# Two sub-layers of a four-layer decoder rewritten, each with one norm in place of two

**Trace summary.** The page is one execution under the profiler, slowest core; times in us unless marked ns, Lnnn a source line. Parts: engine busy times, 40 slices in busy tenths (PEclk is TensorE's granted clock), DMA queues, the critical chain, the costliest instruction groups (busy, mean ns, idle before and its releaser), DMA issues.

```text
span 408.0 us, 8933 instructions; the slowest of 8 cores (405.4 to 408.0 us)
## 1 busy us (share of the span) xinstructions
PE 365.8 (90%) x2982; PEld 254.8 (62%) x2982; DVE 174.0 (43%) x478; ACT 171.9 (42%) x392; POOL 32.2 (8%) x96
## 2 busy tenths in 40 slices
PE   1989998989998999998889889999999999888796
PEld 1777755667654476666557677877755476444574
DVE  1232383264366335921153232425266238665322
ACT  1545355363338332532641223216137434876231
POOL 0610100042011010000000000000010020100000
PEclk9999999999999999999999999789999999999999
DMA  7999930000000000000000000000000000000000
GB/s 180 321 288 206 346 132 2 2 2 2 0 2 2 2 0 2 2 2 0 2 1 2 0 2 2 0 2 1 2 1 2 2 2 2 2 2 4 1 2 13
DMA packets 4635, 15.65 MB, mean 38 GB/s; under 512 B 651, under 2 KB 2603, under 8 KB 3952
## 3 DMA queue, kind: packets, MB, share of 16 engines
q1 hardware_dynamic: 4592, 15.08, 13.0%
HBM read 14.95 MB, written 0.13 MB: 37 GB/s over the span
## 4 chain that ended last, share of the span: by engine, by line
PE 70%; DVE 11%; issue 8%; ACT 7%; DMA 1%; DVEq 1%; POOL 0%; ACTq 0%; SPq 0%; POOLq 0%
PE banks L363 12%; PE banks L450 7%; PE banks L744 4%; PE banks L634 4%; PE banks L544 3%; PE banks L375 3%; PE banks L758 2%; PE banks L779 2%; PE banks L368 2%; PE banks L627 2%; PE banks L1037 2%; PE banks L1090 2%; PE banks L1104 2%; DVE maxima L926 2%; DMA constants<-in_consts 1%
## 5 line engine op out<-in xcount | busy, mean ns | idle before, releaser
L363 PE MATMUL banks<-constants 128*128 128x256 bf16 x804 | 103.1, 278 | 0.4 <-ACT arena L1741 0.4
L363 PEld LDWEIGHTS banks<-constants 128*128 128x128 bf16 x804 | 79.3, 100 | 19.0 <-issue 3.3
L868 ACT ACTIVATE arena<-banks 128x512 f32<-128x512 f32 x80 | 44.8, 596 | 25.7 <-PE banks L661 21.9
L926 DVE TENSOR_REDUCE maxima<-banks 128x2 f32<-128x512 f32 x73 | 47.2, 686 | 16.7 <-PE banks L544 11.0
L544 PE MATMUL banks<-key_stacks,query_stacks 64*128 64x256 bf16 x192 | 34.4, 268 | 1.1 <-ACT query_stacks L513 0.8
L634 PE MATMUL banks<-query_stacks,key_stacks 64*128 64x256 bf16 x192 | 30.1, 266 | 4.6 <-ACT maxima_as_rows L853 2.5
L634 PEld LDWEIGHTS banks<-query_stacks,key_stacks 64*128 64x128 bf16 x192 | 14.3, 94 | 17.7 <-issue 17.4
L371 ACT ACTIVATE squared_tokens<-banks 128x256 f32<-128x256 f32 x14 | 5.4, 383 | 41.3 <-PE banks L368 41.3
L744 PE MATMUL banks<-arena,values_and_ones 128*32 128x256 f32 (+1 forms) x304 | 22.6, 381 | 0.0
L450 PE MATMUL banks<-query_parts,query_selectors 128*128 128x256 bf16 x144 | 20.6, 276 | 1.2 <-DVE query_parts L423 0.6
L513 ACT ACTIVATE query_stacks<-banks 128x512 bf16<-128x512 f32 (+1 forms) x26 | 13.4, 531 | 16.8 <-PE banks L450 16.4
(11 more groups left out here) (588 smaller groups left out, 621.0 us busy)
## 6 DMA issues: line engine op xcount, KB each, us to landing
weights<-in_w SPq DMA_DIRECT2D x2, 1378.0 KB, 28.9
weights<-in_w SPq DMA_DIRECT2D x1, 1636.0 KB, 20.3
weights<-in_w SPq DMA_DIRECT2D x1, 1635.5 KB, 14.6
alibi_offsets<-in_offsets SPq DMA_DIRECT2D x2, 512.0 KB
weights<-in_w SPq DMA_DIRECT2D x1, 962.0 KB, 25.8
weights<-in_w SPq DMA_DIRECT2D x1, 961.5 KB, 23.8
key_selectors<-in_kselect SPq DMA_DIRECT2D x1, 768.0 KB, 8.1
query_selectors<-in_qselect SPq DMA_DIRECT2D x1, 768.0 KB, 8.5
```

What stands on the lines that cost most here:

```text
L363: nc.tensor.matmul(PS[:, bank, 0:T], ONES16[:, 0:128], ONES16[:, 0:T], start=True, stop=True)
L868: nc.scalar.activation(PT[:, n % 8, :], turned_bank(n), ACT.Exp, scale=scale).then_inc(heads_raised, 1)
L926: last = nc.vector.tensor_reduce(top, source.rearrange("p (q k) -> p q k", q=TT), AX.X, ALU.max)
```

**Timings so far.**

| what | value |
|---|---|
| time, median of 3 (range) | 409.05 us (408.93 to 409.73) |
| the profiled execution: its time, its span on the slowest core | 409.51 us, 408.0 us |
| TensorE matmul busy | 365.8 us (90%) |
| VectorE busy | 174.0 us (43%) |
| ScalarE busy | 171.9 us (42%) |
| GpSimd busy | 32.2 us (8%) |
| the chain that ended last, by engine | PE 70%, DVE 11%, issue 8%, ACT 7%, DMA 1% |
| keep_warm matmuls (L363) | 804, 103.1 us, 12% of that chain |

**Task.**

```python
x = x + _L0_attn_ref(_layernorm(x), ...)      # the first sub-layer
...
x = x + _L1_ffn_ref(_layernorm(x), ...)       # the sixth
...
def _layernorm(x, axis=-1, eps=1e-05):
    m = jnp.mean(x, axis=axis, keepdims=True)
    v = jnp.var(x, axis=axis, keepdims=True)
    return (x - m) / jnp.sqrt(v + eps)

def _L0_attn_ref(x, hawk_norm_gamma, input_w, conv_w, conv_b, gates_w, gates_b, forget_base, output_w, ...):
    def hawk(x, ...):
        u = x @ input_w.T
        gate, z = jnp.split(u, 2, axis=-1)
        z = causal_dwconv(z, conv_w, conv_b)               # 4 taps for each channel
        fg = z @ gates_w.T + gates_b
        forget, inp = jnp.split(fg, 2, axis=-1)
        alpha = jnp.exp(-8.0 * jax.nn.softplus(forget_base) * jax.nn.sigmoid(forget))
        beta = jnp.sqrt(1.0 - alpha ** 2 + 1e-06)
        xs = beta * jax.nn.sigmoid(inp) * z
        _, h = jax.lax.associative_scan(combine, (alpha, xs), axis=1)
        return jax.nn.gelu(gate, approximate=False) * h @ output_w.T
    x = x + hawk(rmsnorm(x, hawk_norm_gamma), ...)          # rmsnorm: x / |x| * gamma * sqrt(128)
    x = x + gated_mlp(rmsnorm(x, gmlp_norm_gamma), grow_w, shrink_w)
    return x

def _L1_ffn_ref(x, ...):
    xln = _ln(x, ln1_w, ln1_b)                              # layer norm with gain and bias
    att_out = jax.nn.sigmoid(xln @ Wr) * (xln @ Wv) @ Wo
    rwkv_state = xln @ Ws
    x = x + att_out
    h = _ln(x, ln2_w, ln2_b)
    confidences = ...                                       # sigmoids of h @ three columns
    bids = confidences * capital_shares * difficulty + affinity
    winners = jnp.argmax(bids, axis=-1)                     # one of three bidders for each token
    scale = win_conf / (win_conf + 1e-06)
    hr = jnp.square(jax.nn.relu(jnp.einsum('nc,ech->enh', flat_h, K_rwkv)))   # 2 bidders, 512 wide
    out_rwkv = jnp.einsum('enh,ehc->enc', hr, V_rwkv)
    out_trans = flat_h @ W1 * jax.nn.sigmoid(flat_state @ W2) @ W3
    return x + (the winner's output of the three) * scale
```

**Change tried.** In the first sub-layer one Ln/Exp pair without epsilon now gives the factor for the normed input of the projection; the outer norm's own factor is computed beside it and Y is made later. The four taps of the convolution are multiplied into four copies of the gate weights, and the gates become four accumulated matmuls each on shifted views of the projected input, on top of a bias matmul; the convolution itself is still done for the scan's input. The Gelu of the gate, with its table, is moved behind the decay's Ln and Exp. X takes Y early and then the shrink product directly.

In the sixth sub-layer the first norm has the factor of both norms in one (the epsilon folded in), gain on the multiply, and the norm biases go through the weights as columns in PSUM, computed by twelve one-column matmuls. Eight key blocks go through five banks; ScalarE rectifies all and squares the odd ones, GpSimd squares the even ones. The winner is found in fewer steps. The three outputs are weighted and added to X one by one. Semaphore counts are renumbered throughout.

```diff
...
-        def norm_invert(act, n, eps):
+        def norm_invert(act, n, eps, scale=1.0):
             act.wait_ge(variance_ready, n + 1)
-            nc.scalar.activation(LOG[:, :], PS[:, VARIANCE, 0:T], ACT.Ln, bias=eps).then_inc(log_ready, 1)
+            nc.scalar.activation(LOG[:, :], PS[:, VARIANCE, 0:T], ACT.Ln, bias=eps, scale=scale).then_inc(log_ready, 1)
...
+        def key_bank(i):
+            return PS[:, (2, 3, 1, CENTRED, VARIANCE)[i % 5], 0:T]
+
+        def multiply_key(pe, i):
+            if i >= 5:
+                pe.wait_ge(keys_rectified, i - 4)
+            nc.tensor.matmul(key_bank(i), W("f1_K", 128 * i, 128), XN[:, :], start=True, stop=True).then_inc(keys_multiplied, 1)
+
+        def rectify_key(act, i):
+
+            act.wait_ge(keys_multiplied, i + 1)
+            nc.scalar.activation(f1_key[:, i, :], key_bank(i), ACT.Relu, bias=F1_BIAS[:, 4 + i:5 + i]).then_inc(keys_rectified, 1)
+            if i % 2 == 1:
+                act.wait_ge(keys_rectified, i + 1)
+                nc.scalar.activation(f1_key[:, i, :], f1_key[:, i, :], ACT.Square).then_inc(keys_squared_by_scalar, 1)
+
+        def square_key(pool, i):
+            pool.wait_ge(keys_rectified, i + 1)
+            nc.gpsimd.tensor_tensor(f1_key[:, i, :], f1_key[:, i, :], f1_key[:, i, :], ALU.mult).then_inc(keys_squared_by_gpsimd, 1)
+
+        def bidder_outputs(pe, bidder, bank):
+
+            for i in range(4):
+                pe.wait_ge(keys_squared_by_scalar if i % 2 else keys_squared_by_gpsimd, 2 * bidder + i // 2 + 1)
+                last = nc.tensor.matmul(PS[:, bank, 0:T], W("f1_V", 512 * bidder + 128 * i, 128), f1_key[:, 4 * bidder + i, :],
+                                        start=(i == 0), stop=(i == 3))
+            last.then_inc(bidders_done, 1)
...
-                keep_warm(pe, 16, 7)
-                norm_variance(pe, 1)
-                keep_warm(pe, 15, 7)
                 pe.wait_ge(weights_loaded[0], 16 * WEIGHT_PARTS)
-                pe.wait_ge(normed, 2)
+                for gate in range(2):
+                    nc.tensor.matmul(PS[:, 1 + gate, 0:T], W("hk_gates", 128 * gate, 128), C("hk_cb").to_broadcast([128, T]),
+                                     start=True, stop=False)
+                keep_warm(pe, 7, 7)
+                pe.wait_ge(normed, 1)
                 nc.tensor.matmul(PS[:, 3, 0:T], W("hk_in", 128, 128), XN[:, :], start=True,
                         stop=True).then_inc(product_ready, 1)
                 nc.tensor.matmul(PS[:, 0, 0:T], W("hk_in", 0, 128), XN[:, :], start=True,
                         stop=True).then_inc(product_ready, 1)
-                keep_warm(pe, 19, 7)
-                pe.wait_ge(conv_step, 4)
-                nc.tensor.matmul(PS[:, 1, 0:T], W("hk_gates", 0, 128), hk_conv, start=True,
-                        stop=True).then_inc(product_ready, 1)
-                nc.tensor.matmul(PS[:, 2, 0:T], W("hk_gates", 128, 128), hk_conv, start=True,
-                        stop=True).then_inc(product_ready, 1)
-                keep_warm(pe, 53, 7)
+                keep_warm(pe, 2, 7)
+                pe.wait_ge(gates_scaled, 4)
+                pe.wait_ge(copied_by_vector, 1)
+                pe.wait_ge(gpsimd_ready, 1)
+                for gate in range(2):
+                    for k in range(4):
+                        last = nc.tensor.matmul(PS[:, 1 + gate, 0:T], hk_scaled_gates[:, k, 128 * gate:128 * gate + 128],
+                                                hk_padded[:, k:k + T], start=False, stop=(k == 3))
+                    last.then_inc(product_ready, 1)
+                keep_warm(pe, 42, 7)
                 pe.wait_ge(vector_ready, 1)
                 pe.wait_ge(copied_by_vector, 1)
                 nc.tensor.matmul(PS[:, 3, 0:T], W("hk_out"), hk_gate, start=True, stop=True).then_inc(product_ready,
...
+                norm_variance(pe, 6)
+                for i, (name, bias) in enumerate((("f1_r", "f1_b1"), ("f1_v", "f1_b1"), ("f1_s", "f1_b1"), ("f1_1", "f1_b2"))):
+                    nc.tensor.matmul(PS[:, 6, i:i + 1], W(name), C(bias), start=True, stop=True)
+                for i in range(8):
+                    last = nc.tensor.matmul(PS[:, 6, 4 + i:5 + i], W("f1_K", 128 * i, 128), C("f1_b2"), start=True, stop=True)
+                last.then_inc(f1_biases_ready, 1)
+                keep_warm(pe, 4, 7)
+                pe.wait_ge(normed, 7)
+                nc.tensor.matmul(PS[:, 2, 0:T], W("f1_r"), XN[:, :], start=True, stop=True).then_inc(f1_projected, 1)
+                nc.tensor.matmul(PS[:, 3, 0:T], W("f1_v"), XN[:, :], start=True, stop=True).then_inc(f1_projected, 1)
+                nc.tensor.matmul(PS[:, 0, 0:T], W("f1_s"), XN[:, :], start=True, stop=True).then_inc(f1_projected, 1)
+                keep_warm(pe, 12, 7)
+                pe.wait_ge(value_gated, 1)
+                nc.tensor.matmul(PS[:, 1, 0:T], W("f1_o"), f1_value, start=True, stop=True).then_inc(f1_projected, 1)
+                pe.wait_ge(f1_activated, 2)
+                pe.wait_ge(f1_biases_copied, 1)
+                nc.tensor.matmul(PS[:, 6, 0:T], W("f1_2"), f1_state, start=True, stop=True).then_inc(f1_projected, 1)
+                keep_warm(pe, 4, 7)
+                pe.wait_ge(inner_ready, 2)
                 norm_centre(pe, Y[:, :])
                 keep_warm(pe, 5, 7)
...
+                norm_variance(pe, 7)
+                keep_warm(pe, 12, 7)
+                for t in range(TT):
+                    nc.tensor.matmul(PS[:, 0, 8 * t:8 * t + 7], C("f1_b2").to_broadcast([128, 128]), W("f1_bid"),
+                                     start=(t == 0), stop=False, skip_group_check=True)
+                pe.wait_ge(normed, 8)
+                for t in range(TT):
+                    last = nc.tensor.matmul(PS[:, 0, 8 * t:8 * t + 7], XN[:, 128 * t:128 * t + 128], W("f1_bid"),
+                                            start=False, stop=True, skip_group_check=True)
+                last.then_inc(f1_projected, 1)
+                for i in range(3):
+                    multiply_key(pe, i)
+                nc.tensor.matmul(PS[:, 7, 0:T], W("f1_1"), XN[:, :], start=True, stop=True).then_inc(f1_projected, 1)
+                for i in range(3, 8):
+                    multiply_key(pe, i)
+                pe.wait_ge(keys_rectified, 5)
+                bidder_outputs(pe, 0, CENTRED)
+                pe.wait_ge(bids_split, 4)
+                for t in range(TT):
+                    last = nc.tensor.transpose(PS[0:9, 0, 0:128].bitcast(BF16)[:, 128 * t:128 * t + 128], f1_parts[:, t, :],
+                                               ident16[:, :])
+                last.then_inc(bid_rows_turned, 1)
+                pe.wait_ge(hidden_gated, 1)
+                nc.tensor.matmul(PS[:, 7, 0:T], W("f1_3"), f1_hidden, start=True, stop=True).then_inc(bidders_done, 1)
+                pe.wait_ge(bid_rows_ready, 1)
+                pe.wait_ge(keys_rectified, 8)
+                nc.tensor.matmul(PS[:, 2, 0:T], sel3[:, 0:128], f1_rows, start=True, stop=True).then_inc(bids_spread, 1)
+                nc.tensor.matmul(PS[:, 3, 0:T], sel3[:, 256:384], f1_rows, start=True, stop=True).then_inc(bids_spread, 1)
+                nc.tensor.matmul(PS[:, 1, 0:T], sel3[:, 128:256], f1_rows, start=True, stop=True).then_inc(bids_spread, 1)
+                bidder_outputs(pe, 1, VARIANCE)
+                keep_warm(pe, 7, 6)
...
-                norm_invert(act, 0, C("eps"))
-                act.wait_ge(normed, 1)
-                norm_square(act, Y[:, :])
+                norm_invert(act, 0, C("zero"))
+                nc.scalar.activation(FIRST_LOG, PS[:, VARIANCE, 0:T], ACT.Ln, bias=C("eps")).then_inc(first_logged, 1)
+                act.wait_ge(first_logged, 1)
+                nc.scalar.activation(FIRST_RSTD, FIRST_LOG, ACT.Exp, scale=-0.5).then_inc(first_inverted, 1)
+                load_table(ACT.Sigmoid, 1)
                 act.wait_ge(tiles_transposed, 2)
                 nc.scalar.activation(CTX[:, :], PS[:, 6, 0:T], ACT.Copy).then_inc(copied_by_scalar, 1)
-                norm_invert(act, 1, C("zero"))
-                load_table(ACT.Gelu, 0)
-                act.wait_ge(product_ready, 2)
-                nc.scalar.activation(hk_gate, PS[:, 0, 0:T], ACT.Gelu).then_inc(activation_ready, 1)
-                load_table(ACT.Sigmoid, 1)
                 act.wait_ge(product_ready, 3)
                 nc.scalar.activation(hk_forget, PS[:, 1, 0:T], ACT.Sigmoid,
                         bias=C("hk_gb")).then_inc(activation_ready, 1)
...
                         1)).then_inc(activation_ready, 1)
                 load_table(ACT.Exp, 2)
                 act.wait_ge(prepared, DECAY_RATE)
-                act.wait_ge(activation_ready, 2)
+                act.wait_ge(activation_ready, 1)
                 nc.scalar.activation(hk_decay0, hk_forget, ACT.Exp, scale=lam[:, 0:1]).then_inc(activation_ready,
                         1)
-                load_table(ACT.Ln, 3)
```

(138 more changed lines are left out.)

441 lines of the change are left out of this document (148 added, 293 removed).

**Outcome.** The kernel now needs 3.3% less time.

The changed kernel takes 395.74 us (394.73 to 395.76, four runs) against 408.99 us before: 0.9668 of the time, with a 95% interval of 0.9655 to 0.9681, or 13.3 us less. The forecast was 393.0 us, in a range of 389.5 to 397.5.

What follows compares the result with a forecast made beforehand. No engine's throughput was taken as the bound: each of the two sub-layers is one chain of dependent steps. 409.05 - 2.5 (first sub-layer) - 13.5 (sixth) = 393 us, predicted 393.0, between 389.5 and 397.5.

Steps and rivals of the forecast that it cites:

- One norm for two, first sub-layer: First sub-layer: projection's input ready where the first scaled Y was; second square, variance, Ln and Exp go, 2.9 us gained.
- all its steps together: First sub-layer, with 0.3 us from earlier Gelus in the gated MLP: net gain 2.5 us.
- The fused convolution gains nothing, the late Gelu costs: First sub-layer: four VectorE taps against eight matmuls about even; Gelu with its table behind the last Exp, minus 0.6 us.
- The sixth sub-layer: Sixth sub-layer: net gain 13.5 us, the stage then lasting about 20 us from the norm.
- Up to the bids: Sixth sub-layer: normed tokens 4.2 us sooner, about 1 taken back, another 0.8 gained; bids near 201 instead of 204.96.
- From the bids to the next centring: Sixth sub-layer: about 10.5 us in place of the old chain's 20.1 us.
- ScalarE's run of Relus, squares and copies: Sixth sub-layer, after the bids: longest piece, about 7 us, followed by the second bidder's matmuls, products and additions.
- GpSimd's squares: Part of the strongest way to a slower result: they and VectorE's small operations hold each other up; slower given 0.02.
- I see no sign of it in the rows: Dismissed risk: idling TensorE's clock falls in later attention stages, eating all 16 us, ending near 411 us; slower given 0.02.

**Why the prediction was right, and where it missed.**

**Outcome and main cause.** The kernel became 13.3 us faster, because both sub-layers are single chains of dependent steps and the change takes steps out. On a core whose clock never fell, the span went from 405.5 to 388.4 us: 12.6 us of it in the sixth sub-layer, of which 8.8 come from taking the two bidders side by side with the bids (from the bids to the seventh sub-layer's queries 23.8 us before, 15.0 after) and 3.8 from the double norm and the folded gain and bias. With the sixth sub-layer rewritten alone the kernel took 396.99 us, 11.8 under the kernel before.

**One norm for two, first sub-layer: forecast 2.9 us, right.** On the slowest core the input projection starts 2.3 us after the variance begins where it took 5.3, 3.0 us less. On a core at full clock it is 3.4 less, since there the keep_warm block of the kernel before behind the first variance (16 matmuls in 2.24 us) had also held up the second norm's variance. The whole sub-layer, from its first variance to the next centring, went from 26.60 to 24.09 us on the slowest core, 2.5 us, which is also the forecast for all its steps together.

**The fused convolution gains nothing, the late Gelu costs: forecast -0.6 us, about right.** From the input to the output projection it takes 12.2 us where it took 11.4. The eight gate matmuls take 3.7 us, and the Gelu with its table load of 1.28 us is last. The Trainium skill, in "ScalarE: Activation LUTs" under "What ACT_TABLE_LOAD costs", gives 1283 ns for a load and some 1380 ns more for a drain; the first agrees with the trace, while of the drain none is seen, as the next activation starts 0.01 us behind the load.

**The sixth sub-layer: forecast 13.5 us, 12.6 at full clock.** Up to the bids the forecast was 11.2 us from the variance, and it took 11.2. From the bids to the next centring it was 10.5, and it took 11.3. ScalarE's run of Relus, squares and copies was forecast as the longest piece there, about 7 us up to the second bidder's matmuls; these start 8.1 us after the bids, and ScalarE does not release them. It sets the pace for the first 4.8 us, up to its fifth Relu, which releases the first bidder's matmuls. Behind these TensorE works through its own order, the first bidder 2.0 us, then the turned bids, the third output's product and the three spreads 1.3 us, and only then the second bidder, 1.4 us after ScalarE's last square (203.81 + 0.42 = 204.23 us, the second bidder at 205.66). So the step was mis-sized by 0.8 us, and its second half lies on another engine. GpSimd's squares, 0.61 us each, held nothing up.

**The step that failed: "I see no sign of it in the rows".** The forecast named the fall of the clock behind a less busy TensorE as the way to the other side, but put it in the attention stages, priced it at the whole gain and gave it no term in the sum. It falls, elsewhere and for less, and 393.0 was 2.7 us too low. Twelve one-column matmuls at 0.21 us each bring the clock down to 1.2 GHz on 19 of 24 cores, over three profiles, just before the projections, where each microsecond lost to the clock (one minus the granted clock, summed over time) is one of the chain: 3.3 us between the slowest core and an unthrottled one. An idle stretch of 2.5 to 2.8 us ahead of the first sub-layer's output projection, 0.8 before, does it on one to three cores of eight, for 1.2 to 1.4 us. Each is shown by its removal: with 28 or 13 dense matmuls for the columns no core fell in the sixth sub-layer (24 cores), and with 64 keep_warm matmuls instead of 42 none fell in the first (16 cores). The Trainium skill, "TensorE: Matmul & The Clock Gate", under "What's actually happening", has the clock set by how busy TensorE has been recently. The idle stretch agrees with that; the columns stand where the records show TensorE as busy 4.00 us of 4.00, so a busy share read from the records does not give the fall away. Under "Terms" the same page of the Trainium skill puts the penalty at the time spent throttled times one minus the share of the clock that is passed; at half the clock, matmuls of 0.85 us for 0.43 agree with it.

**What the clock took in all.** The slowest core was 1.8 us behind an unthrottled one in the kernel before and 5.5 us behind after the change. That difference of 3.7 us, off 17.1 us on the core at full clock, is the 13.4 us by which the slowest span fell. Not all of it is the clock. In the profiled execution the slowest core of the kernel before had paid about 2.7 us for 3.4 us lost in the eighth sub-layer (179.2 us from the seventh's queries to the end, where the unthrottled core took 176.5), and the slowest core after paid 3.4 us for 3.4 lost in the sixth (115.5 and 10.1 us in the two stages where a core without a fall took 114.5 and 7.7), and had begun its first norm 1.0 us later than the unthrottled core. What is plain is that the low stretch moved to a dearer place: a microsecond lost costs a whole one in the sixth, and 0.6 to 0.9 of one in the eighth. Across all cores timed, a microsecond lost to the clock went with 0.5 us of span before and with 0.9 after (straight lines fitted to the records, so a correlation).

**What stays open.** Taking the new falls away gives part of it back, once. Against the kernel before, timed beside each on the same chip, the changed kernel took 13.3 and 12.9 us less, the one with the columns replaced 13.7, the one with the idle stretch filled 14.4, and the one with both, on which no core fell in either sub-layer, 14.4 again. The eighth, whose code is unchanged, then lost 3.4 us on four cores, where it had lost at most 1.7 on any core of the changed kernel. The eleven cores that lost 3.4 us in the sixth, over three profiles, all passed the eighth without a fall. So the falls depend on each other and on when a core arrives, but what sets the amount in the eighth was not isolated; the clock falls in or right behind its run of 33-column fp32 matmuls (on core 0 of the changed kernel the run stands from 245.1 to 248.6 us and the clock falls at about 248), but these were not replaced in any run. Of the 1.6 us between the 16.0 forecast and these 14.4, 0.8 is the mis-sized piece behind the bids and up to 0.5 what the two fills cost themselves; the rest is unaccounted for.

**What to carry to other kernels.**

In a chain of dependent steps, sum the steps that leave; here that gave 16.0 us, where cores at full clock gained 16.6 to 17.1. Then look at what the change leaves TensorE with at each place: very small matmuls or a gap where dense filler stood can halve the clock for the real matmuls behind, and a filler block counted for the old wait must be counted again for the new one. When a piece of work is spread over several engines, follow the order of each engine's own stream too: here the piece ended on TensorE's order and not on the engine with the most work. With eight cores, read the span of a core that kept its clock beside the slowest one, and do not book a removed fall as a gain until the slowest core shows it.

**What the runs showed that was not expected.**

A run of twelve one-column fp32 matmuls takes 2.6 us at full clock, 0.21 us each, half of the 0.43 us for one of 256 columns, and can bring the clock down although the records show TensorE busy without a gap: core 7 lists 4.00 us busy of 4.00 between 188 and 192 us, at a mean clock of 0.77.

Identical programs on the eight cores fell differently in one execution: of the changed kernel's cores in the sixth sub-layer, four lost 3.4 us, one 1.7, three nothing. And a fall spared in one sub-layer came back some 55 us later in another: with both new causes removed, the eighth sub-layer ran at 0.62 of the clock for 9 us on the slowest core.
